# A Mamba block with a mixture of low-rank experts: task sections set by kind of block, a later gated product, a shorter first split and a later context load

## The diff under test

The sections of the tasks stood in functions and literals; now tables hold them by kind of block: the first block of the first batch (`first0`), its blocks 1 to 5 (`first`), 6 and 7; the first block of the second batch (`mid0`), the other middle blocks with three (`mid3`) and with two (`mid2`) half projections, blocks 6 and 7 of the middle batches, and the last batch. Most entries repeat the old section; others differ by one to three. Besides:

- the gated product is made in section 3 instead of 2 in blocks 1 to 7;
- in the two middle batches GpSimd makes the drive of state 14 instead of 13, in block 0 that of state 4 instead of 3;
- the first split has five steps: its mid and low parts are made for 64 and then 32 partitions, the rest is kept in a PSUM row, and the decay of state 1 waits for it;
- the next batch's context is loaded after the first rows of B and C instead of before the store of them.

```diff
-FIRST_SPLITS = 6
+FIRST_SPLITS = 5
...
-DECAY_AT = [(n - 2) % DS for n in range(DS)]
-DECAY_AT[12] = DECAY_AT[13] = 10
+SKIP_AT = {'first0': 6,
+    'first': 7,
+    'first6': 3,
+    'first7': 6,
+    'mid0': 5,
+    'mid3': 6,
+    'mid2': 8,
+    'mid6': 6,
+    'mid7': 6,
+    'last': 4}
...
+Y_AT = {'first0': 2,
+    'first': 3,
+    'first6': 3,
+    'first7': 3,
+    'mid0': 2,
...
+    'last': 2}
+STEPS = {'rows0': (1, 4, 6, 11, 14),
+    'rows1': (1, 3, 7, 10, 14),
+    'rows2': (1, 3, 7, 10, 14),
+    'rows3': (1, 3, 6, 11, 14),
+    'pool0': (1, 6, 11, 14),
+    'pool6': (1, 6, 14),
+    'pool7': (1, 14),
+    'k0': (3, 5, 8, 10, 13),
+    'k6': (3, 5, 13),
+    'k7': (5, 8, 10, 13),
+    'k3': (4, 8, 11, 13)}
...
 def gate_at(E):
-    if E % NE == NE - 1 and E // NE + 1 < B:
-        return (5, 6) if E // NE + 1 in DIAGONALS else (4, 5)
-    return ((3, 4) if E < NE else (4, 5)) if ON_PE[E] else (2, 3)
+    return GATE_AT[kind(E)]
 
 def skip_at(E):
-    if E < LATE or ON_PE[E] or E % NE == NE - 1:
-        return 6
-    return 7 if HALVES[E] else 9
+    return SKIP_AT[kind(E)]
...
-B_ROWS = [(1, 3, 6, 11, 14), (1, 3, 7, 10, 13), (1, 3, 7, 10, 13), (1, 3, 6, 11, 14)]
+B_ROWS = [STEPS[f"rows{b}"] for b in range(B)]
...
                 if c == NE - 1:
                     load_u_again(0)
-                    for k in range(NK):
-                        load_ctx(1, k)
                 store_u(c)
             store_bc(0)
             load_b(0, 0)
             load_c(0)
             load_b(0, 1)
             load_c(1)
+            for k in range(NK):
+                load_ctx(1, k)
+            load_b(0, 2)
             load_c(2)
-            for i in range(2, KEPT):
+            for i in range(3, KEPT):
                 load_b(0, i)
...
                 if (E, n) in P_INDEX:
                     after(act, scan_done, q - 1)
+                    if q == 1:
+                        act.wait_ge(first_split, FIRST_SPLITS)
                     to = row[n % 2]
...
-            rest = state[0:96, 0, :]
-            for i, (what, to, of) in enumerate((("copy", parts[:, :], xd[0:96, :]), ("less", rest, xd[0:96, :]),
-                                                ("copy", parts[32:64, :], state[32:64, 0, :]), ("copy", parts[64:96, :], state[64:96, 0, :]),
-                                                ("less", rest, rest), ("copy", parts[64:96, :], state[64:96, 0, :]))):
+            rest = row[1]
+            for i, (what, to, of, less) in enumerate((("copy", parts[:, :], xd[0:96, :], None), ("less", rest[0:64, :], xd[0:64, :], parts[0:64, :]),
+                                                      ("copy", parts[0:64, :], rest[0:64, :], None), ("less", rest[0:32, :], rest[0:32, :], parts[0:32, :]),
+                                                      ("copy", parts[0:32, :], rest[0:32, :], None))):
...
-                if m == 2 and E:
+                if m == Y_AT[kind(E)] and E:
                     gated_y(E - 1)
```

More of the change, by code:

```diff
@@ L25 @@
 FROM_PARTS = 3
-FIRST_SPLITS = 6
+FIRST_SPLITS = 5
 FIRST_TAIL = NBLK - LATE
 RING, DECAYS, STATES, PRODS, DRIVES = 6, 3, 4, 4, 1
-DIAGONALS_AT = {(NBLK - NE - 1, 12): (B - 1, 4), (NBLK - NE, 2): (B - 1, 8), (NBLK - NE, 4): (B - 1, 11),
-                (NBLK - NE, 6): (B - 1, 13)}
-DECAY_AT = [(n - 2) % DS for n in range(DS)]
-DECAY_AT[12] = DECAY_AT[13] = 10
+GATE_AT = {'first0': (2, 3),
+    'first': (3, 4),
+    'first6': (3, 4),
+    'first7': (4, 5),
+    'mid0': (2, 3),
+    'mid3': (2, 3),
+    'mid2': (2, 3),
+    'mid6': (2, 3),
+    'mid7': (4, 5),
+    'last': (4, 6)}
@@ new lines @@
+SIZES_AT = {'first0': (0, 1),
+    'first': (1, 2),
+    'first6': (0, 1),
+    'first7': (6, 7),
+    'mid0': (0, 1),
+    'mid3': (0, 1),
+    'mid2': (0, 1),
+    'mid6': (0, 1),
+    'mid7': (6, 7),
+    'last': (2, 3)}
+SKIP_AT = {'first0': 6,
[8 more added lines that the diff above has]
+    'last': 4}
+FRONT_AT = {'first0': (((2, 3, 4, 4), (5, 6, 7, 8), (9, 10, 11, 12)), (6, 9, 14), (6, 10, 15)),
+    'first': (((3, 3, 5, 5), (6, 6, 8, 8), (10, 10, 11, 12)), (6, 9, 13), (7, 10, 14)),
[7 rows of a table added]
+    'last': (((5, 5, 5, 5), (8, 8, 8, 8), (12, 12, 12, 12)), (7, 10, 14), (7, 10, 15))}
@@ new lines @@
+ROWS_AT = {'first0': (6, 7, 7, 7, 9, 9, 10, 10),
+    'first': (6, 6, 8, 8, 9, 9, 10, 10),
[7 rows of a table added]
+    'last': (6, 6, 7, 8, 8, 9, 10, 10)}
+DENSE_AT = {'first0': (2, 3, 4, 11, 12, 13, 13, 14, 14, 15, 15, 15, 15, 15),
+    'first': (2, 3, 4, 11, 12, 13, 13, 14, 14, 15, 15, 15, 15, 15),
[7 rows of a table added]
+    'last': (2, 3, 4, 11, 12, 13, 13, 14, 14, 15, 15, 15, 15, 15)}
+SUM_AT = {'first0': (1, 13),
+    'first': (1, 13),
+    'first6': (1, 13),
+    'first7': (1, 13),
+    'mid0': (0, 12),
+    'mid3': (1, 13),
+    'mid2': (1, 13),
+    'mid6': (2, 12),
+    'mid7': (1, 12),
+    'last': (1, 13)}
@@ new lines @@
+Y_AT = {'first0': 2,
[3 more added lines that the diff above has]
+    'mid0': 2,
+    'mid3': 2,
+    'mid2': 2,
+    'mid6': 2,
+    'mid7': 2,
+    'last': 2}
[10 more added lines that the diff above has]
+    'k3': (4, 8, 11, 13)}
+ACT_AT = {'first0': (7, 8, 9, 10, 11, 11, 13, 14, 15, 9, 10, 10),
+    'first': (7, 8, 9, 10, 11, 11, 13, 14, 15, 9, 10, 10),
[7 rows of a table added]
+    'last': (8, 8, 9, 10, 11, 11, 13, 14, 15, 9, 10, 12)}
@@ new lines @@
+POOL_AT = {'first0': (2, 6, 10, 14, 12),
+    'first': (1, 6, 10, 15, 12),
+    'first6': (3, 6, 10, 14, 12),
+    'first7': (2, 6, 10, 14, 12),
+    'mid0': (2, 6, 10, 14, 12),
+    'mid3': (2, 6, 10, 14, 12),
+    'mid2': (3, 6, 10, 14, 12),
+    'mid6': (2, 7, 10, 14, 12),
+    'mid7': (2, 7, 10, 14, 12),
+    'last': (2, 7, 10, 14, 12)}
+DIAGONALS_AT = {(NBLK - NE - 1, 12): (B - 1, STEPS["k3"][0]), (NBLK - NE, 2): (B - 1, STEPS["k3"][1]),
+                (NBLK - NE, 4): (B - 1, STEPS["k3"][2]), (NBLK - NE, 6): (B - 1, STEPS["k3"][3])}
@@ L41, in decay_at @@
 def decay_at(E, n):
-    return 12 if n == 13 and 11 not in ON_POOL[E] else DECAY_AT[n]
+    if n in (11, 12, 13):
+        return ACT_AT[kind(E)][n - 2]
+    return (n - 2) % DS
 FRONT = [[(0, 0), (0, 1), (1, 0)], [(2, 0), (2, 1), (1, 1)], [(3, 0), (3, 1)], [(4, 0), (4, 1), (5, 0)],
@@ L60, with kind @@
 HALF_INDEX = {u: i for i, u in enumerate(u for row in HALVES for u in row)}
-SPREAD_OUT = (((2, 3, 4, 4), (5, 6, 7, 8), (9, 10, 11, 12)), (6, 10, 14), (6, 10, 15))
-IN_ONE_GO = (((5,), (8,), (12,)), (7, 10, 14), (7, 10, 15))
-IN_TWOS = (((3, 3, 5, 5), (6, 6, 8, 8), (10, 10, 11, 11)), (6, 9, 13), (7, 10, 14))
+def kind(E):
+    b, r = E // NE, E % NE
+    if b == B - 1:
+        return "last"
+    if r > NE - 3:
+        return ("first" if b == 0 else "mid") + str(r)
+    if b == 0:
+        return "first0" if r == 0 else "first"
+    return "mid0" if E == NE else "mid3" if len(HALVES[E]) == 3 else "mid2"
 def front_plan(E):
-    if ON_PE[E] and len(HALVES[E]):
-        return IN_TWOS
-    return SPREAD_OUT if E < LATE and E % NE < NE - 1 else IN_ONE_GO
+    return FRONT_AT[kind(E)]
 def gate_at(E):
-    if E % NE == NE - 1 and E // NE + 1 < B:
-        return (5, 6) if E // NE + 1 in DIAGONALS else (4, 5)
-    return ((3, 4) if E < NE else (4, 5)) if ON_PE[E] else (2, 3)
+    return GATE_AT[kind(E)]
 def skip_at(E):
-    if E < LATE or ON_PE[E] or E % NE == NE - 1:
-        return 6
-    return 7 if HALVES[E] else 9
+    return SKIP_AT[kind(E)]
 def sizes_at(E):
-    if E % NE == NE - 1 and E // NE + 1 < B:
-        return (7, 8) if E // NE + 1 in DIAGONALS else (6, 7)
-    return ((1, 2) if E < NE else (2, 3)) if ON_PE[E] else (0, 1)
+    return SIZES_AT[kind(E)]
 COMPLETE = [[(E // NE + 1) * NE + c for c in FINISH[E % NE]] if E // NE + 1 < B else [] for E in range(NBLK)]
@@ L108 @@
 KEPT = 5
-B_ROWS = [(1, 3, 6, 11, 14), (1, 3, 7, 10, 13), (1, 3, 7, 10, 13), (1, 3, 6, 11, 14)]
-DIAGONALS = {0: (3, 5, 8, 10, 13), B - 1: (4, 8, 11, 13)}
-FEWER = {0: (), NE - 2: (3, 5, 13), NE - 1: (5, 8, 10, 13)}
+B_ROWS = [STEPS[f"rows{b}"] for b in range(B)]
+DIAGONALS = {0: STEPS["k0"], B - 1: STEPS["k3"]}
+FEWER = {0: (), NE - 2: STEPS["k6"], NE - 1: STEPS["k7"]}
 ON_PE = [FEWER.get(E, DIAGONALS.get(E // NE, ())) for E in range(NBLK)]
-POOL_ROWS = {0: (1, 6, 11, 14), B - 1: (1, 6, 14)}
-ON_POOL = [(1, 14) if E == NE - 1 else (1, 6, 14) if E == NE - 2 else POOL_ROWS[E // NE] if ON_PE[E] else B_ROWS[E // NE] for E in range(NBLK)]
+POOL_ROWS = {0: STEPS["pool0"], B - 1: STEPS["rows3"][0::2]}
+ON_POOL = [STEPS["pool7"] if E == NE - 1 else STEPS["pool6"] if E == NE - 2 else POOL_ROWS[E // NE] if ON_PE[E] else B_ROWS[E // NE] for E in range(NBLK)]
 P_STEPS = [(E, n) for E in range(NBLK) for n in ON_POOL[E]]
@@ L291, in front_bank @@
         def front_bank(E, i):
-            return bank_a if front_plan(E) is not IN_ONE_GO and i != 1 else bank_b
+            return bank_a if E < LATE and i != 1 else bank_b
         def diagonal(b, n):
@@ L796, in section @@
                     dt_half(E + 1, sizes_at(E).index(m))
-                if dense and m in (2, 3):
```

(63 more changed lines are left out.)

## The program it belongs to

```python
x = x + ssm(ctx, layernorm(x), ...)
x = x + ffn(layernorm(x), ...)

def ssm(hidden, z, ...):                       # 1024 channels, 16 states, 1024 steps
    x = einsum('ed,bld->bel', in_proj_w, hidden)
    u = silu(causal_conv4(x) + conv_b)         # depthwise, 4 taps
    x_dbl = einsum('ke,bel->bkl', x_proj_w, u) # 32 rows dt, 16 rows B, 16 rows C
    delta = softplus(einsum('er,brl->bel', dt_proj_w, dt_lo) + dt_proj_b)
    state_t = state_{t-1} * exp(delta_t * A) + delta_t * u_t * B_t
    y_t = sum_n state_t[n] * C_t[n]
    return swapaxes((y + D * u) * silu(z), 1, 2)

def ffn(x, ...):
    y = x @ W_base.T + b_base
    gates = softmax(top2(x @ W_router.T))      # 8 experts of rank 8
    return y + sum_e gates[e] * (x @ A_w[e].T @ B_w[e].T) * 2
```

## Baseline

| | before |
|---|---|
| median of 3 runs | 2006.5 us (2006.43 to 2007.82) |
| profiled execution, its own time | 2006.92 us |
| span in the profile | 2005.1 us |
| PE busy | 1808.7 us (90%) |
| DVE busy | 1676.2 us (84%) |
| POOL busy | 1646.9 us (82%) |
| ACT busy | 1405.0 us (70%) |
| mean granted PE clock | 0.958 of full speed |

### Its profile

The page is one execution under the profiler, slowest core; times in us unless marked ns, Lnnn a source line. Parts: engine busy times, 40 slices in busy tenths (PEclk is TensorE's granted clock), DMA queues, the critical chain, the costliest instruction groups (busy, mean ns, idle before and its releaser), DMA issues.

```text
span 2005.1 us, 25365 instructions
## 1 busy us (share of the span) xinstructions
PE 1808.7 (90%) x9116; PEld 1183.7 (59%) x9116; DVE 1676.2 (84%) x1255; ACT 1405.0 (70%) x2103; POOL 1646.9 (82%) x525
## 2 busy tenths in 40 slices
PE   8778789788779999899999899899899999999999
PEld 3346666666556555555556555555677777766554
DVE  3698888899999899998999899999899999995111
ACT  3486676666678888767878878767977777774332
POOL 0298999888999999899999999899899999997100
PEclk9889999889889999999999999999899999999999
DMA  4677777786798998797888898698677777776100
GB/s 155 225 217 227 221 237 226 245 284 240 266 330 232 277 265 265 237 320 271 284 230 259 274 266 264 226 323 264 218 239 242 239 240 242 239 247 219 53 32 32
DMA packets 127933, 469.75 MB, mean 234 GB/s; under 512 B 11072, under 2 KB 44096, under 8 KB 95040
## 3 DMA queue, kind: packets, MB, share of 16 engines
q1 hardware_dynamic: 114800, 419.93, 61.0%
q0 software_dynamic: 13008, 48.21, 12.3%
HBM read 381.62 MB, written 62.91 MB: 222 GB/s over the span
## 4 chain that ended last, share of the span: by engine, by line
PE 41%; DVE 23%; ACT 13%; issue 13%; POOL 7%; DMA 2%; DVEq 0%; POOLq 0%; SPq 0%; ACTq 0%
DVE state L1436 13%; PE bank_a L700 10%; PE y_ps L641 9%; DVE row L1418 7%; POOL prod L1585 5%; PE bank_b L550 4%; ACT decay L1100 3%; ACT L881 3%; PE bank_b L700 3%; PE row L722 3%; PE row L598 2%; PE row L635 2%; POOL drive_rows L1577 2%; PE bank_a L711 1%; PE bank_b L560 1%
## 5 line engine op out<-in xcount | busy, mean ns | idle before, releaser
L1585 POOL TENSOR_TENSOR prod<-state,c_rows 128x2048 f32<-128x2048 f32 x256 | 1188.5, 4655 | 88.1 <-DVE state L1436 61.1
L1436 DVE TENSOR_TENSOR_SCAN state<-decay,row 128x1024 f32<-128x1024 f32 x378 | 860.9, 2284 | 27.4 <-PE row L635 10.8
L641 PEld LDWEIGHTS y_ps<-ident,prod 128*128 128x128 f32 x4096 | 495.2, 147 | 286.2 <-issue 169.2
L641 PE MATMUL y_ps<-ident,prod 128*128 128x128 f32 x4096 | 563.2, 284 | 83.1 <-POOL prod L1585 83.0
L1100 ACT ACTIVATE decay<-delta,a 128x1024 f32<-128x1024 f32 x378 | 427.8, 1139 | 50.6 <-DVE state L1436 49.4
L1418 DVE TENSOR_TENSOR row<-du,row 128x1024 f32<-128x1024 f32 x314 | 380.2, 1211 | 37.8 <-PE row L598 37.8
L700 PE MATMUL bank_a<-w_o,xnT 128*128 128x512 f32 x816 | 386.9, 604 | 10.4 <-ACT sums L1190 10.4
L1577 POOL TENSOR_TENSOR drive_rows<-du,b_rows 128x1024 f32<-128x1024 f32 x134 | 343.8, 2565 | 33.6 <-DVE state L1436 26.8
L1436 DVE TENSOR_TENSOR_SCAN state<-row,drive_rows 128x1024 f32<-128x1024 f32 x134 | 304.9, 2275 | 26.8 <-ACT row L1100 17.5
L1100 ACT ACTIVATE row<-delta,a 128x1024 f32<-128x1024 f32 x134 | 149.4, 1115 | 167.5 <-DVE state L1436 167.3
L700 PEld LDWEIGHTS bank_a<-w_o,xnT 128*128 128x128 f32 x816 | 152.2, 192 | 155.3 <-issue 124.0
(11 more groups left out here) (180 smaller groups left out, 2012.7 us busy)
## 6 DMA issues: line engine op xcount, KB each, us to landing
c_rows<-bc_d SPq DMA_DIRECT2D x256, 1024.0 KB, 6.2
xrow<-in_x SPq DMA_DIRECT2D x32, 512.0 KB, 8.4
skip<-u_d SPq DMA_DIRECT2D x32, 512.0 KB, 7.0
yy_d<-yy_xn SPq DMA_DIRECT2D x32, 512.0 KB, 10.1
conv<-yy_xn POOLq DMA_DIRECT2D x15, 1023.0 KB, 12.3
u_d<-conv SPq DMA_DIRECT2D x24, 512.0 KB, 9.1
ctx<-u_d SPq DMA_DIRECT2D x48, 256.0 KB, 6.4
x<-in_x SPq DMA_DIRECT2D x24, 512.0 KB, 11.2
```

Of the source, the lines that this page charges most:

```text
L641: last = nc.tensor.matmul(y_ps[:, i * P:(i + 1) * P], source[:, i * P:(i + 1) * P], ident[:, :], start=(first and i % (H // P) == 0), stop ...
L1436: nc.vector.tensor_tensor_scan(state[:, q % STATES, :], factor, term, 0.0, ALU.mult, ALU.add).then_inc(scan_done, 1)
L1585: nc.gpsimd.tensor_tensor(prod[:, i:i + 2, :], state[:, i:i + 2, :], c_rows[:, c:c + 2, :], ALU.mult).then_inc(prod_ready, 1)
```

## Expected

Scans on the vector engine were taken to set the first batch's pace, with vector, pool and tensor engines nearly full from 500 to 1,700 us. 9 + 3 + 3 = 15 us off 2006.5 gave 1991.5 us, range 1979 to 2006.

## On the chip

Run time went down by 0.72%.

| | before | after |
|---|---|---|
| median | 2007.16 us (2006.43 to 2013.82, 4 runs) | 1991.3 us (1990.52 to 1992.24, 4 runs) |
| ratio to before, 95% interval | | 0.9928 (0.9909 to 0.9947) |
| span of the profiled execution | 2005.1 us | 1989.7 us |
| PE, DVE, POOL, ACT busy, us | 1808.7, 1676.2, 1646.9, 1405.0 | 1809.7, 1671.4, 1645.3, 1405.3 |
| mean granted PE clock | 0.958 | 0.957 |

The kernel became 0.7% faster. The engines do the same work; what went is idle time.

The account below looks back on a forecast made before the run.

Parts of the forecast that it names:

- The gated product later: First batch, from the second block on: one more scan covers the 15.8 us wait before the product; 9 us kept.
- The start: Kernel's start: second scan 4 us earlier through later context and a cast gone, 1 us taken back, net 3 us.
- The dense blocks: Resettled sections of these blocks: moved pool steps and projections touch some of the 30.9 us spread-row wait; 3 us.

## Review

### Why the time was foretold and the main step was not

**The main cause.** The largest single part of the gain, about half of it, comes from an entry that the prediction did not speak of: near the end of blocks 1 to 4 GpSimd issues an accumulating transfer one section later, behind the block's last products instead of ahead of them. Alone in the kernel before, this took 7.4 us off (1998.03 us against 2005.39 us, ratio 0.9964, 0.9951 to 0.9976). The whole change without it took 2002.41 us, a ratio of 0.999 (0.9974 to 1.0006), where the whole change has 0.9928 (0.9909 to 0.9947). In nine of the ten executions without it the mean granted clock was lower, too (0.947 to 0.953, where the kernel before had 0.954 to 0.961 on the same chip), so part of this second difference came with a lower clock, and how much, and in which blocks, is not known. The issue holds GpSimd for about a microsecond: with the issue ahead of it, the next drive began 1.0 us later against its block's first scan (0.3 us before that scan instead of 1.3 us). The Trainium skill, in "GPSIMD Engine Reference", "4. When to use GPSIMD", says that for a transfer issued there a pair of GpSimd's own cores writes the descriptors. The products behind the issue took 5.3 instead of 5.0 us as well, so TensorE's sum of them began 1.35 us later.

**TensorE's clock doubled that.** The last sums of a block wait for these products, and TensorE idles there. Before the change it idled 1.76 us in block 3; the granted clock fell to 0.50 within that idle time, and the sum and most of the drive behind it ran at 0.50. Over the 8 us around it blocks 2 to 5 had 0.75 to 0.79. With the transfer later TensorE idled 0.96 us in block 3, and three of the four blocks were granted 0.99 to 1.00; these got 2.0 to 2.8 us shorter, and the one at 0.57, which idled 1.43 us, did not. So of the 2.8 us by which the last sum came sooner in block 3 about half is GpSimd's and half TensorE at its full level. The Trainium skill, in "TensorE: Matmul & The Clock Gate", "Part 1: The HAM clock gate", puts it as "the default state is throttled, and activity releases the throttle". Block 3 agrees, with 1.00 where the idle was short. That the shorter idle time kept the clock up is argued, not shown: in the whole change a block with 1.30 us of idle time had 1.00, and without the later transfer a block with 0.98 us had 0.79.

**The gated product later: the step that failed.** The prediction counted 9 us kept of a 15.8 us wait in front of the gated product, since one more scan would cover it. The wait did go, but alone the move was worth 2.8 us (ratio 0.9986, 0.9975 to 0.9997), of which its trace shows nothing in blocks 2 to 5 (218.6 us against 218.4 us). Putting it back in the changed kernel cost nothing that the intervals, about 4 us to either side, can tell (1991.62 us against 1991.3 us, ratio 0.9928 both times); in the traces blocks 2 to 5 took 208.4 us with the product back, and 206.3 us with the whole change. The prediction had named the way in which the gain would be given back, the drives that TensorE makes coming late, and had sized that wrong, at 6.8 of 15.8 us: the waits for these drives in blocks 1 to 5 rose from 8.2 to 20.3 us when the product alone was moved, while 14.3 us in front of the product went. The product's wait was where a late chain showed, and the chain itself, from GpSimd's products to TensorE's sums, had become no shorter. That the first batch still gave what was foretold was luck, an offset of other things: in the profiled execution blocks 1 to 5 gained 14.2 us, through the transfer for the most part, and block 6 lost 5.0 us.

**Block 6.** Its loss was no effect of its new sections. In the trace of the whole change TensorE was granted 0.50 of its clock, the 1.2 GHz of its two levels of 1.2 and 2.4 GHz, for the block's first 15 us. The same sections in the trace of another kernel had 0.89 and took 51.8 us instead of 56.7 us, as against 51.7 us before the change; with the sections put back the kernel took 1990.67 us, the same as with them.

**The start.** Foretold: second scan 4 us earlier, 1 us taken back by the later context, 3 us net. Measured in the traces: the second scan started 4.16 us earlier (91.63 to 87.47 us), of which 0.54 us was there already at the store of B and C; the first projection waited 2.45 us for the context; at the first scan of block 1 the kernel was 2.8 us ahead. Inside block 0 the lead fell from 4.2 to 1.6 us, where VectorE waited 2.54 us for a spread row (0.94 us before), and came back to 2.8 us, where a wait for ScalarE was 0.68 instead of 2.23 us. So this step held in size, and the store, the split and the late context that it named are seen in the trace. The context and the shorter split were not run apart, and a spread row's wait is not shown to be the context's.

**The dense blocks.** Foretold: 3 us, from the wait for spread rows, the largest there. That wait did not shrink (30.9 us before, 33.0 us after). From the start of block 9 to the last scan the kernel gained 2.2 us, but that small figure hides a loss. In blocks 13 and 21 the first half's taps had moved two sections back, and held the bank that the second projection needs. With this one entry put back the kernel took 1983.64 us, 0.9886 of before instead of 0.9928, and gained 8.4 us over these blocks in its trace. With the entry as changed no gain is shown there: two kernels that leave these blocks as they were, the one with the product alone moved and the one with the transfer alone moved, gained 3.3 and 2.8 us against the same trace. So this term failed too, and the 2.2 us came near its 3 us by chance. What the other entries of these blocks are worth was not taken apart; of what the traces show as gained there, 1.6 us in block 18 and 1.8 us in block 30 appear as well in the kernel in which only the product of the first batch was moved, so they are not theirs.

**What stays open.** Whether the skip sums and the projection's last matmul, which moved by one section in blocks 1 to 5, add anything: with the product put back blocks 2 to 5 gained 10.1 us, with the transfer alone 6.8 us, and there one block fell to the low clock. Without the transfer they gained 3.5 us, with the product alone nothing. Both pairs speak for some 3 us, from one trace each.

### What to carry to other kernels

A wait that one instruction shows is not yet its worth: moving the instruction away from a late chain moves the wait to the chain's next reader. Follow the chain back to the engine that made it late, here a transfer's issue among the products of a GpSimd that is busy nine tenths of the time (245 of 273 us in blocks 1 to 5 before), and move that. When tables of many entries are reset together, compare the starts of a repeated instruction block by block: the blocks that lost time stand out, even where the sum is a gain.

### What the runs showed of the hardware

The granted clock of the same instructions differs from one trace to the next, and by much: block 6 ran its first 15 us at 0.50 in one and at 0.89 in another with the same sections, and took 56.7 and 51.8 us. Just before that block TensorE had been idle for 3.75 us in the first and 3.77 us in the second. The kernel before had the same idle time, 3.77 us, and got 0.81 over the block's first 15 us. A loss in a single block of a single trace is therefore to be looked up in its clock, and in a second trace, before it is put down to a change.
